# Delta rule scan: GpSimd folds its products in half, TensorE sums 8 planes instead of 16

## The diff under test

GpSimd's product is stored in the order of S, in two buffers that alternate by step. A new GpSimd instruction adds columns 0 to 7 of each row to columns 8 to 15 and writes 8 planes of 64, which TensorE sums. The copy of -v is issued two steps ahead, after the fold, no longer one step ahead and before the product. GpSimd takes over the residual addition and the last sum for beta's logarithm: ScalarE forms relu(-x) in a further instruction, GpSimd adds it to the softplus, and ScalarE's exponential takes scale -1. Some waits move with them: `stats3` on VectorE follows after step 6, the third normalisation's `rstd3` on GpSimd after step 7.

```diff
--- before.py
+++ after.py
@@ -1182,14 +1182,16 @@
         base = [sb(f"base{p}", [128, NT3, C]) for p in range(2)]
         D = [sb(f"qkvb{p}", [128, CH, 4 * HD]) for p in range(2)]
         O = [sb(f"o{p}", [128, CH, HD]) for p in range(2)]
-        ksq, bab = sb("ksq", [128, CH, HD]), sb("bab", [128, CH, HD])
+        ksq, bab, bneg = (sb(n, [128, CH, HD]) for n in ("ksq", "bab", "bneg"))
         ss, inv = sb("ss", [128, CH * HH]), sb("inv", [128, CH * HH])
         S, ou = (sb(n, [128, HD * DH]) for n in ("state", "outer"))
         mk = [sb(f"mk{n}", [128, HD, DH + 1]) for n in range(2)]
-        mqp = [sb(f"mqp{n}", [128, 4, HD * DH]) for n in range(2)]
-
-        brest = [mqp[n][0:3].rearrange("p t n -> p (t n)")[:, 0:NB] for n in range(2)]
-        bias = mqp[0][0:3].rearrange("p t n -> p (t n)")[:, NB:2 * NB]
+        mq = [sb(f"mq{n}", [128, HD * DH]) for n in range(2)]
+        fold = [sb(f"fold{n}", [128, 4, HD * DH // 2]) for n in range(2)]
+        xw = [sb(f"xw{n}", [128, E8, C]) for n in range(2)]
+
+        brest = [fold[n][0:3].rearrange("p t n -> p (t n)")[:, 0:NB] for n in range(2)]
+        bias = xw[0][0:3].rearrange("p e n -> p (e n)")[:, 0:NB]
         u = sb("u", [128, HD])
         otm = sb("otm", [128, NT3, C])
         ott = [sb(f"ot{i}", [128, CT, 128]) for i in range(NT3)]
@@ -1201,7 +1203,6 @@
         dtile = [sb(f"dt{i}", [128, CT, 128]) for i in range(NT3)]
         mx, lgs, ex, sm, rc = sb("mx", [128, NT3]), sb("lgs", [128, NT3, E8]), sb("ex", [128, NT3, E8]), sb("sm", [128, NT3]), sb("rc", [128, NT3])
         mask, mr, wm = sb("mask", [128, NT3, E8]), sb("mr", [128, NT3]), sb("wm", [128, NT3, E8])
-        xw = [sb(f"xw{n}", [128, E8, C]) for n in range(2)]
         xt = [sb(f"xt{n}", [128, 2, CT, 128]) for n in range(2)]
         outb = sb("outb", [128, NT3, C])
 
@@ -1228,7 +1229,7 @@
         s_xw, s_f, s_fe, s_yd, s_oe, s_od = (sem(n) for n in (
             "weighted", "xt_done", "xt_evac", "out_summed", "out_evac", "out_stored"))
 
-        s_red, s_oev = sem("o_reduced"), sem("o_evac")
+        s_red, s_oev, s_fold = sem("o_reduced"), sem("o_evac"), sem("mq_folded")
         s_l1, s_l3, s_lstep, s_lrt, s_lkb, s_st, s_mq, s_pv, s_pv3, s_nd, s_vin, s_rk = (sem(n) for n in (
             "stats1_chain", "stats3_chain", "step_chain", "router_chain", "k_chain", "state_ready", "mq_ready", "rstd1_chain", "rstd3_chain", "norm3_ready", "v_in", "retrieved"))
 
@@ -1390,15 +1391,36 @@
                         pool.wait_ge(s_dl[c.par], c.half(16 * HG, 16 * HG))
                         pool.sem_inc(s_turn, 1)
                         value(c, 0)
-                    if t + 1 < steps_of(c):
-                        value(c, t + 1)
+                        value(c, 1)
+                    wait(pool, s_fold, c.of(CH, t - 1))
+                    pool.sem_inc(s_turn, 1)
+                    pool.wait_ge(s_st, c.of(CH, t + 1))
+                    pool.sem_inc(s_turn, 1)
+                    V.tensor_tensor(heads(mq[t % 2][:]), heads(S[:]), along_i(D[c.par][:, t, 0:HD]), ALU.mult).then_inc(s_mq, 1)
                     n = t // OB
                     wait(pool, s_red, c.of(NOB, n - 1))
                     pool.sem_inc(s_turn, 1)
-                    pool.wait_ge(s_st, c.of(CH, t + 1))
+                    pool.wait_ge(s_mq, c.of(CH, t + 1))
                     pool.sem_inc(s_turn, 1)
-                    out = mqp[(c.par + n) % 2][:, t % OB, :].rearrange("p (j h i) -> p h i j", h=HH, i=DH)
-                    V.tensor_tensor(out, heads(S[:]), along_i(D[c.par][:, t, 0:HD]), ALU.mult).then_inc(s_mq, 1)
+                    x = mq[t % 2][:].rearrange("p (r j) -> p r j", j=DH)
+                    out = fold[(c.par + n) % 2][:, t % OB, :].rearrange("p (j r) -> p r j", r=HD)
+                    V.tensor_tensor(out, x[:, :, 0:DH // 2], x[:, :, DH // 2:], ALU.add).then_inc(s_fold, 1)
+                    if t + 2 < steps_of(c):
+                        value(c, t + 2)
+
+            def add_base(k):
+                pool.wait_ge(s_woe, k.of(NT3, NT3))
+                pool.sem_inc(s_turn, 1)
+                pool.wait_ge(s_base, k.of(1, 1))
+                pool.sem_inc(s_turn, 1)
+                wait(pool, s_yd, k.of(NT3, -NT3))
+                pool.sem_inc(s_turn, 1)
+                V.tensor_tensor(h3[k.par][:], wo[:], base[k.par][:], ALU.add).then_inc(s_h3, 1)
+
+            def beta_sum(k):
+                pool.wait_ge(s_sp, k.of(1, 1))
+                pool.sem_inc(s_turn, 1)
+                V.tensor_tensor(bab[:], bab[:], bneg[:], ALU.add).then_inc(s_bl, 1)
 
             def body(c, prep, delta, post, routed, loads=True):
                 if delta:
@@ -1408,11 +1430,23 @@
                 if delta:
                     steps(c, 2, 5)
                 if post:
+                    add_base(c + (-1))
+                if delta:
+                    steps(c, 5, 8)
+                if post:
                     rstd3(c + (-1))
                 if delta:
-                    steps(c, 5, CH)
-
-            schedule(pool, body, lambda: rstd1(Turn(0)))
+                    steps(c, 8, 11)
+                if prep:
+                    beta_sum(c + 1)
+                if delta:
+                    steps(c, 11, CH)
+
+            def prologue():
+                rstd1(Turn(0))
+                beta_sum(Turn(0))
+
+            schedule(pool, body, prologue)
 
         @block.tensor
         def _(pe):
@@ -1597,15 +1631,15 @@
 
             def reduce_steps(c, n):
 
-                pe.wait_ge(s_mq, c.of(CH, min(OB * (n + 1), steps_of(c))))
+                pe.wait_ge(s_fold, c.of(CH, min(OB * (n + 1), steps_of(c))))
                 if n < 2:
                     out = po[:, n * OB * HD:(n + 1) * OB * HD]
                     wait(pe, s_oev, c.of(2, 0))
                 else:
                     out = pt[1][:, OB * HD:2 * OB * HD]
-                x = mqp[(c.par + n) % 2][:].rearrange("p t (j r) -> p t j r", j=DH)
-                for j in range(DH):
-                    last = V.matmul(out, ident[:], x[:, :, j, :], start=j == 0, stop=j == DH - 1)
+                x = fold[(c.par + n) % 2][:].rearrange("p t (j r) -> p t j r", r=HD)
+                for j in range(DH // 2):
+                    last = V.matmul(out, ident[:], x[:, :, j, :], start=j == 0, stop=j == DH // 2 - 1)
                 last.then_inc(s_red, 1)
 
             schedule(pe, body, lambda: prep_chunk(Turn(0), False))
@@ -1660,6 +1694,7 @@
                 d = D[k.par]
                 act.wait_ge(s_dl[k.par], k.half(16 * HG, 16 * HG))
                 V.activation(ksq[:], d[:, :, HD:2 * HD], ACT.Square).then_inc(s_sq, 1)
+                V.activation(bneg[:], d[:, :, 3 * HD:4 * HD], ACT.Relu, scale=-1.0)
                 V.activation(bab[:], d[:, :, 3 * HD:4 * HD], ACT.Abs).then_inc(s_a, 1)
                 act.wait_ge(s_a, k.of(3, 1))
                 V.activation(bab[:], bab[:], ACT.Exp, scale=-1.0).then_inc(s_a, 1)
@@ -1673,7 +1708,7 @@
                 act.wait_ge(s_a, k.of(3, 3))
                 V.activation(inv[:], inv[:], ACT.Exp, scale=-0.5).then_inc(s_inv, 1)
                 act.wait_ge(s_bl, k.of(1, 1))
-                V.activation(d[:, :, 3 * HD:4 * HD], d[:, :, 3 * HD:4 * HD], ACT.Exp).then_inc(s_beta, 1)
+                V.activation(d[:, :, 3 * HD:4 * HD], bab[:], ACT.Exp, scale=-1.0).then_inc(s_beta, 1)
 
             def attention_rows(k):
                 def turned(i):
@@ -1849,9 +1884,6 @@
                 dve.wait_ge(s_sq, k.of(1, 1))
                 l_kb.then(V.tensor_reduce(ks, ksq[:].rearrange("p t (h j) -> p (t h) j", h=HH), AX.X, ALU.add))
                 V.tensor_scalar(ss[:], ks, 1e-12, None, ALU.max).then_inc(s_ss, 1)
-                dve.wait_ge(s_sp, k.of(1, 1))
-                b = D[k.par][:, :, 3 * HD:4 * HD]
-                V.scalar_tensor_tensor(b, b, 0.0, bab[:], ALU.min, ALU.subtract).then_inc(s_bl, 1)
                 l_kb.end()
 
             def keys_end(k):
@@ -1859,11 +1891,7 @@
                 kk = D[k.par][:, :, HD:2 * HD].rearrange("p t (h j) -> p t h j", h=HH)
                 V.tensor_tensor(kn.rearrange("p t (h j) -> p t h j", h=HH), kk, inv[:].rearrange("p (t h) -> p t h", h=HH).unsqueeze(3).broadcast_to([128, CH, HH, DH]), ALU.mult).then_inc(s_kn, 1)
 
-            def add_base(k):
-                dve.wait_ge(s_woe, k.of(NT3, NT3))
-                dve.wait_ge(s_base, k.of(1, 1))
-                wait(dve, s_yd, k.of(NT3, -NT3))
-                V.tensor_tensor(h3[k.par][:], wo[:], base[k.par][:], ALU.add).then_inc(s_h3, 1)
+            def stats3(k):
                 dve.wait_ge(s_h3, k.of(1, 1))
                 stats(k, h3[k.par], st3, mv3, l_st3, s_st3)
 
@@ -1900,13 +1928,11 @@
                 if prep:
                     stats1(c + 1)
                 if delta:
-                    steps(c, 2, 5)
+                    steps(c, 2, 7)
                 if post:
-                    add_base(c + (-1))
+                    stats3(c + (-1))
                 if delta:
```

(4 more changed lines are left out.)

## The program it belongs to

```python
def _L1_attn_ref(x, ln_g, ln_b, w_qkvb, b_qkvb, w_out, b_out):
...
    proj = normed @ w_qkvb + b_qkvb
    q, k, v, beta_pre = jnp.split(proj, 4, axis=-1)
    beta = jax.nn.sigmoid(beta_pre)
...
    k = k / jnp.maximum(jnp.linalg.norm(k, axis=-1, keepdims=True), NORM_EPS)
...
    def step(S, inp):
        q_t, k_t, v_t, beta_t = inp
        retrieval = jnp.einsum('bhij,bhj->bhi', S, k_t)
        S = S + jnp.einsum('bhi,bhj->bhij', beta_t * (v_t - retrieval), k_t)
        o_t = jnp.einsum('bhij,bhj->bhi', S, q_t)
        return (S, o_t)
    _, out_t = lax.scan(step, S0, (q, k, v, beta))
    scan_out = out_t.transpose(1, 0, 2, 3).reshape(b, t, NH * D)
    return x + scan_out @ w_out + b_out
```

## The kernel as it stood

| what | value |
|---|---|
| median of 3 runs | 2915.3 us (2914.86 to 2924.31) |
| the profiled execution | 2924.49 us, span 2922.7 us |
| busy over the span | PE 2339.0 us (80%), DVE 1730.0 (59%), ACT 1046.1 (36%), POOL 820.3 (28%) |
| busy from 2200 to 2300 us | PE 88.46 us, DVE 72.72, ACT 38.09, POOL 40.32 |
| busy from 2300 to 2400 us | PE 89.67 us, DVE 77.00, ACT 41.08, POOL 37.99 |
| VectorE's residual addition (L1866), shortest and median | 957 and 3046 ns |
| start of the sums into pt in the chain of waits | 2114.98, 2206.86, 2298.94 us |

### Its profile

One profiled execution on the slowest core, in us unless ns is written; L12 is line 12 of the kernel. 1 busy time (PEld: TensorE's weight loads), 2 busy tenths in 40 slices (PEclk: granted clock), 3 DMA queues, 4 the chain that ended last, 5 costly groups with the idle time before them and its releaser, 6 DMA issues. The chain is left out here.

```text
span 2922.7 us, 28872 instructions
## 1 busy us (share of the span) xinstructions
PE 2339.0 (80%) x9134; PEld 1631.9 (56%) x9134; DVE 1730.0 (59%) x2270; ACT 1046.1 (36%) x1974; POOL 820.3 (28%) x709
## 2 busy tenths in 40 slices
PE   4888888888887417999982578889888898888988
PEld 3555555555554206666650346567665666656776
DVE  4666666566656375000002998877787777887731
ACT  2554445445544101222211123344333443344432
POOL 0121111111211005242421554443443434444320
PEclk6888888888988755999996778989888898899999
DMA  2000000000000100132313122112221122211200
GB/s 81 14 14 13 22 18 13 13 19 20 13 13 19 73 0 19 48 93 63 81 17 104 49 60 63 44 36 64 54 63 36 43 63 54 63 36 47 57 16 9
DMA packets 105329, 119.19 MB, mean 41 GB/s; under 512 B 35096, under 2 KB 95593, under 8 KB 102940
## 3 DMA queue, kind: packets, MB, share of 16 engines
q1 hardware_dynamic: 88264, 101.93, 12.3%
q0 software_dynamic: 11520, 10.85, 2.2%
q10 hardware_dynamic: 5460, 5.41, 0.6%
HBM read 68.60 MB, written 49.52 MB: 40 GB/s over the span
## 5 line engine op out<-in xcount | busy, mean ns | idle before, releaser
L1401 POOL TENSOR_TENSOR d_mqp<-d_state,d_qkvb 128x1024 f32<-128x1024 f32 x165 | 394.7, 2392 | 646.3 <-DVE d_state L1836 612.0
L289 POOL TENSOR_TENSOR tmp<-tmp 128x330 f32<-128x330 f32 x128 | 135.5, 1073 | 835.3 <-ACT tmp L538 835.3
L1548 PE MATMUL d_py<-d_wex,d_xt 128*128 128x256 f32 x1344 | 335.9, 401 | 35.8 <-ACT d_xt L1707 35.8
L1548 PEld LDWEIGHTS d_py<-d_wex,d_xt 128*128 128x128 f32 x1344 | 258.1, 200 | 84.8 <-ACT d_xt L1707 50.7
L1830 DVE TENSOR_REDUCE d_pk<-d_mk 128x64 f32<-128x1088 f32 x165 | 213.7, 1295 | 15.5 <-POOL d_mk L1384 1.4
L1836 DVE TENSOR_TENSOR d_state<-d_state,d_outer 128x1024 f32<-128x1024 f32 x165 | 202.1, 1225 | 11.7 <-POOL d_mqp L1401 5.9
L1827 DVE TENSOR_TENSOR d_mk<-d_state,d_pk 128x1024 f32<-128x1024 f32 x165 | 200.4, 1214 | 12.8 <-issue 8.7
L1833 DVE TENSOR_TENSOR d_outer<-d_u,d_pk 128x1024 f32<-128x1024 f32 x165 | 201.3, 1220 | 5.7
L1608 PE MATMUL d_po<-d_mqp,d_ident 128*128 128x256 f32 x896 | 199.7, 381 | 1.8 <-POOL d_mqp L1401 1.8
L1432 PE MATMUL d_pj<-d_wqkvb,d_nt 128*128 128x512 f32 x336 | 195.9, 711 | 0.0
L1608 PEld LDWEIGHTS d_po<-d_mqp,d_ident 128*128 128x128 f32 x896 | 171.2, 191 | 31.3 <-issue 6.0
(11 more groups left out here) (267 smaller groups left out, 3969.9 us busy)
## 6 DMA issues: line engine op xcount, KB each, us to landing
proj_rows<-d_pr SPq DMA_DIRECT2D x42, 512.0 KB, 2.6
d_qkvb<-proj_rows SPq DMA_DIRECT2D x56, 384.0 KB, 6.6
e_w<-in_w SPq DMA_DIRECT2D x8, 1028.0 KB
e_w<-in_w SPq DMA_DIRECT2D x8, 1024.0 KB
d_h<-acc_rows SPq DMA_DIRECT2D x42, 128.0 KB
o_rows<-d_o SPq DMA_DIRECT2D x56, 96.0 KB, 2.1
d_otm<-o_rows SPq DMA_DIRECT2D x42, 128.0 KB, 2.2
out_dram<-d_outb ACTq DMA_DIRECT2D x41, 128.0 KB
```

The source lines that it names most:

```text
L1401: V.tensor_tensor(out, heads(S[:]), along_i(D[c.par][:, t, 0:HD]), ALU.mult).then_inc(s_mq, 1)
L1548: last = V.matmul(py[:, 0:C], xt[q % 2][:, n // CT, c, :], wex[:, c, e * C:(e + 1) * C], start=False, stop=q == 3 and n == 2 * CT - 1)
```

## On the chip

Faster: a run takes 1.4% less time than it did.

The changed kernel took 2882.16 us (median of 4 runs, 2875.61 to 2883.21) against 2919.81 us of the kernel before beside it: ratio 0.9861, 95% interval 0.9839 to 0.9882, so 1.4% faster. The forecast was 2812 us, with a range down to 2765 and up to 2862: the direction held, the gain of some 38 us is a third of the 106 us that were summed up, and the time lies above the range.

A forecast was written before the change was run, and what follows sets the result against it. TensorE was taken to set the period: 8.6 us a chunk over eleven chunks gives 95 us, plus 8 at the end and 3 early, 106 off 2915, so 2809; stated 2812 us, range 2765 to 2862.

The forecast's parts named there:

- The sums on TensorE: Three groups of sums per chunk, 22.4 us on TensorE, are halved, so 11.2 us of them go.
- the first two groups come off in full: Two groups of sums ahead of the logits on TensorE: their whole saving, 6.9 us a chunk, shortens the chunk.
- The third group: Sums beside VectorE's router: cut to 4.3 us, TensorE then waits about 2.6 us, so only 1.7 us come off.
- GpSimd against VectorE: GpSimd's added work may delay VectorE's state update some 0.3 us a step, 4 us a chunk, covered by VectorE's wait.
- The rival: Fold takes 2.4 us, every state update waits it out: 230 us on VectorE, about 2925 us; chance of slower 0.04.
- the early chunks: Chunks at the start, which VectorE bounds: 3 us saved in all.
- the last sums: Exposed sums at the end of the kernel: halving them saves 8 us.

## Looking back

### Why the forecast had the direction right and the size wrong

**The sums on TensorE: right.** The forecast took 11.2 us a chunk off the three groups of sums. They went from 7.07, 7.07 and 8.7 us to 3.62, 3.62 and 5.4 us, 10.2 us less, and TensorE's busy time in a chunk (twelve steps of the scan, 92.1 us before the change) from 81.7 to 72.4 us.

**The step that failed: "the first two groups come off in full".** The forecast read TensorE as the limit all through the chunk, because it was busy for 88 to 90 of 100 us, and let both groups ahead of the logits count in full, 6.9 us. Only the first did: -3.45 us. The second lies beside ScalarE's in-order work: evacuation of the experts' tile 1, eight weighted rows (3.3 us), keys and beta (3.3 us before, 4.0 after), normed rows (1.6 us), and then the copy that tile 2 waits for. From the end of tile 1 to tile 2's first product took 10.0 us before and 10.7 us after, though the sums in between were 3.45 us shorter. TensorE's idle time before that product rose from 0.98 to 3.85 us, with another 1.1 us before the transposes. The chain of waits of the kernel before already said so: it held one of the two groups of sums in po per chunk, 6.91 us, and went through ScalarE at the other. Its page says it too: the sums in po were busy for 199.7 us, 6.8% of the span, and are 3% of the span in the chain. Work of TensorE that only fills a stretch of another engine is not on the path.

**Main cause.** Of the 10.2 us a chunk taken off the sums, 6.0 us came back as TensorE's idle time, nearly all of it waits for ScalarE: 2.9 to 5.8 us for its copies and 0 to 2.75 us for its weighted rows. About 4 of the 6 lie ahead of the experts' tile 2, most of the rest ahead of the next chunk's tile 0, behind the router. With ScalarE's keys and beta operations cut to a twelfth of their columns the changed kernel took 2841 us instead of 2882, and with seven of eight weighted rows left out as well 2781 us, with both waits gone. These totals alone don't show it, for the same cuts made the kernel before faster too, by 40 and 74 us. The stretch that holds the second group does: with both cuts it took 8.93 us with the long sums and 5.48 with the halved ones, so there the 3.45 us came off in full. VectorE and GpSimd were not the cause: with the fold cut to an eighth the kernel took 2878 us and a chunk the same 88.7 us.

**A term left out: the Relu.** ScalarE got one more operation for beta, 0.73 us a chunk, in the very stretch that held TensorE. The forecast costed what GpSimd took over and not this. Its price is seen in the stretch, +0.73 us: with beta's logarithm back on VectorE and no Relu the stretch took 9.98 us again instead of 10.71. The whole kernel then took 2882.6 us, no less; in the chunks traced the output projection ran at the lower clock (10.1 us instead of 8.0), other stretches became shorter, and what the median lost in the end is not shown.

**The third group: right in size.** The forecast let 1.7 of its 4.3 us through, since the next tile waits for router and weighted rows. Measured: -3.34 us in the sums and +1.91 us up to tile 0's first product, so 1.4 us. The halved group took 5.2 us, not the 4.3 of the forecast, and the wait for the weighted rows was 1.5 us, not 2.6.

**A term left out: TensorE's clock.** The granted clock in four chunks was 0.89 before and 0.88 after. Products at the lower of its two levels cost 0.9 us a chunk more than before, as a balance of three stretches: after the 3.85 us wait the first eight products of tile 2 took 3.13 us instead of 1.99, tile 0 lost time too, and the output projection gained 2.0 us. The windows of that stretch in the kernel after show 1.00, then 0.54, then 1.00 again:

```profile
2253.60:2259.60 6.00, 2.15 (x12) 1.42 (x12) 5.83 (x7) 5.93 (x10) 5.82 (x4) 1.00 0.05 16
2260.50:2264.00 3.50, 3.50 (x12) 2.88 (x11) 3.40 (x4) 0.35 (x1) 2.56 (x2) 0.54 0.00 0
2264.00:2273.00 9.00, 7.81 (x47) 6.66 (x46) 0.14 (x1) 2.27 (x6) 4.34 (x4) 1.00 0.05 15
```

By the Trainium skill's page "TensorE: Matmul & The Clock Gate", Part 1, the clock is halved after the engine has been idle and restored by work; the trace agrees for this stretch, the fall to the 1.2 GHz level following one in which TensorE was busy 2.15 of 6.0 us. A fall came without a long wait too: the output projection before the change ran its later products at the lower level, four in 2.07 us instead of 1.13, after a stretch (2229.61 to 2233.00 us) in which TensorE was busy 2.02 of 3.39 us and no wait was over 1.4 us.

**GpSimd against VectorE: right that it is covered, too large in size.** The forecast feared that GpSimd's work would hold the state update up, by some 4 us a chunk, hidden by VectorE's wait. The update's mean went from 1225 to 1369 ns, 1.7 us for twelve steps. The rival, in which every update waits out a fold of 2.4 us, did not come: the fold took 1.35 us in the mean. Its sum was wrong too: 230 us on VectorE less 130 of slack, against savings of 106, make 2909 us of 2915 and not the 2925 stated. In single steps one waits for the other, here in the kernel after:

```profile
2254.95 1.27 POOL L1407 TENSOR_TENSOR d_fold<-d_mq 128x512 f32<-128x512 f32 x1 [0.18 <-POOL d_mq L1399]
2255.37 1.92 DVE L1871 TENSOR_TENSOR d_state<-d_state,d_outer 128x1024 f32<-128x1024 f32 x1
```

The update began at 2255.37 us, the fold ended at 2256.22, and the update took 0.70 us more than its usual 1.22. The Trainium skill's page "SBUF — State Buffer", section "SBUF: two separate sides", says that a GpSimd operation that reads SBUF and a VectorE operation with two SBUF inputs share one pair of ports as an exclusive lock. The trace agrees for the update, which has two SBUF inputs: it took 0.70 us more, beside a fold that ran on for 0.85 us of it. VectorE still waited 10.4 us a chunk for the logits (7.9 before), so this cost nothing.

**The sum by chunk.** First group of sums -3.45, second group 0, third group with the path to tile 0 -1.43, the Relu +0.73, the clock +0.93 (+1.23, -1.98 and +1.68 in tile 0, output projection and tile 2), others -0.19: -3.4 us, as the periods of 92.1 and 88.7 us show. The forecast had -8.6 us a chunk.

**The sum of the kernel.** The two traced executions are 41.5 us apart (spans of 2922.7 and 2881.2 us). The eleven full chunks, from 1757.34 us before and 1750.29 after, took 1000.15 and 964.87 us: 35.3 us less, where the forecast had 95. Their start was 7.05 us earlier, of which 2.0 us were there before the scan's first step; the forecast gave the early chunks 3 us. The end gave nothing, 165.2 and 166.0 us, where the forecast had 8 us for the last sums. These did fall, from 15.58 to 6.99 us for the last two groups, but TensorE waited 5.62 us more for a copy of ScalarE's ahead of them (at 2766.82 us) and the part behind them took 2.8 us longer.

**What stays open.** How much the clock gives or takes can't be foretold from these runs. The kernel before, with its keys and beta operations cut to a twelfth, gained 3.35 us a chunk though its wait fell by 1.0 us, because the granted clock went from 0.89 to 0.92. The changed kernel so cut is therefore only 43 us faster than the kernel before so cut, hardly more than the 38 without the cut; its stretch with the second group still took 7.8 us against 8.9, behind the weighted rows. And the whole effect is not ScalarE's alone: with ScalarE relieved in both kernels, 79.9 against 84.5 us a chunk, the distance grew only from 38 to 56 us: the two groups in po gave their 6.9 us in full, but then VectorE's scan, 72.3 us busy, ends last, and TensorE waits 4.85 us for its last step's fold. How large the gain would be with ScalarE and VectorE both out of the way wasn't tried.

### What to carry to other kernels

An engine that is busy 90% of the time is still not on the path everywhere: before counting what a shorter piece of work gives, look for that very piece in the chain of waits, and where the chain runs through another engine beside it, count only the idle time that is there. Put new work on an engine only after asking in which stretch it falls: 0.73 us on ScalarE, which was busy a third of the time, stood on the path. When one engine is relieved by 10 us a chunk, list the next two limits; here they were ScalarE's order and, at 80 us a chunk, the scan on VectorE. And where TensorE's clock moves with an edit, compare the same stretch in two traces and not only two totals: the cut that took 3.35 us a chunk off the kernel before had freed 1.0 us.

### What was not expected of the hardware

The same work of TensorE took 81.7 or 79.4 us a chunk, with the granted clock at 0.89 or 0.92, as a wait elsewhere in the chunk changed by 1 us. One and the same output projection took 10.04 us before the change, 8.06 after it, and 10.04 again with beta's logarithm back on VectorE, each time with the same instructions. A change of about a microsecond in a repeated stage was worth 3.4 us a chunk in one kernel (1.0 us less wait) and nothing in the median of another (0.73 us less on ScalarE).
